# Six stages on one core: the first loads and splits of the two last stages moved into the stages before them

## The chip, the core and the metric

The kernel runs on one core of a Trainium2 chip. A core has TensorE (PE, matrix products and transposes into PSUM), VectorE (DVE), ScalarE (ACT), GpSimd (POOL) and SyncE (SP), which only issues transfers here. They run programs of their own and meet at semaphores. The time is that of the whole program on the device, in microseconds (us), lower is better. For each of several runs there is one number; the profile is of one further execution.

## The reference

It is a decoder of two layers on x of 8 sequences x 256 rows x 256 channels, with six steps, each added to x and normalised over the channels. The three last ones are those that matter here:

```python
x = _layernorm(x + _L0_attn_ref(x, ...))        # stage gla
x = _layernorm(x + _L0_xattn_ref(x, ctx, ...))  # stage cross
x = _layernorm(x + _L0_ffn_ref(x, ...))         # stage experts
x = _layernorm(x + _L1_attn_ref(x, ...))        # stage rotary
x = _layernorm(x + _L1_xattn_ref(x, ctx, kept)) # stage memory
x = _layernorm(x + _L1_ffn_ref(x, ...))         # stage route

# _L1_xattn_ref: 1601 memory tokens per sequence are keys and values at once
scores = einsum('bsd,bmd->bsm', x, memory) / sqrt(256)
scores = where(mask, scores, -1e30)
out = einsum('bsm,bmd->bsd', softmax(scores), memory)   # 0 where no token is valid

# _L1_ffn_ref: 8 experts that share one MLP, top 2, at most 64 rows each
probs = softmax(x @ router_w.T);  top_p, top_i = top_k(probs, 2)
h = gelu(x_kept @ w1.T + b1) @ w2.T + b2       # w1 1024 x 256, w2 256 x 1024
out = sum over the kept picks of h * top_p
```

`_L1_attn_ref` is causal attention with 32 heads of 64 channels and rotary positions. All is f32.

## The kernel before

**Stages.** `build` runs six stage functions one after another. Each is a block with one program per engine; between two blocks all engines meet, and the semaphores of the stage are cleared by GpSimd. Rows go from stage to stage through DRAM. While one stage runs, a helper class may already load and split weights of a later one: `CrossEarly` during gla and `RotaryEarly` during experts; `memory_stage` and `routed_stage` have none before.

**Products.** An f32 product is made of three f16 passes: each operand is split into a high part (a cast on ScalarE) and a low part (a subtraction on VectorE or GpSimd), and TensorE adds hi x hi, hi x lo and lo x hi. Only transposes and route's logits are f32 on TensorE.

**Rotary** (`rotary_stage`) counts steps m, one for each of the 256 pairs of sequence and head, HEADS of them; every engine's program walks m from its first to its last with fixed distances: ScalarE makes the exponential of head m+1 and the high half of the turned probabilities of head m, VectorE the low half and the maxima, GpSimd splits outputs of four heads at a time (`split_outputs`) and SyncE turns them with transposing transfers.

**Memory** (`memory_stage`) treats 8 sequences of 1601 tokens in 16 units of 128 rows. The keys come in four chunks of 512, 512, 512 and 65 columns. A unit has four slots q; around slot q TensorE makes the scores of q+4, turns the probabilities of q-2 and mixes the values of q-4. ScalarE takes the exponential of a unit (L1989) and the high parts, among them `keys_hi` (L1974) and `values_hi` of the next sequence between the slots of this one; GpSimd turns the mask bytes into an additive f32 mask (`slots`, L1840) and makes the low parts of keys and values; VectorE makes masked maxima (L2047) and low parts of the probabilities. For the first sequence the keys are split ahead of the loop: by ScalarE in `keys_hi(0, j)` and by VectorE in `first_keys_lo`. SyncE issues for each sequence rows (L1795), keys (L1798), mask (L1802), values (L1806, L1808), two sequences ahead.

**Route** (`routed_stage`) loads 8 sequences of rows and its weights; TensorE turns x of sequence i (`turn`, L2796) and makes the router's logits (`logits`, L2805: products with 8 columns) one sequence later, then the hidden products (`hidden`, L2817; q counts 8 parts f for each of 4 pairs of sequences, three PSUM banks in turn), and after the first 8 of them the down products. ScalarE copies the turned x twice (f32 and high part), splits w1 (`weights_hi`, L2873) and w2 (L2898), takes the softmax's exponential and the gelu (L2880) with its high part (L2884). VectorE makes the low parts (`weights_lo`, L2913) and the picks.

## Time and profile before

| | |
|---|---|
| median of 3 runs | 3105.64 us (3103.76 to 3105.76) |
| the profiled execution | 3106.02 us, of which 3104.2 us are the profile's span |
| busy share: PE, DVE, ACT, POOL | 92%, 71%, 59%, 62% |
| rotary | from 2207.15 on (first issue of its rows) |
| memory | from 2771.35 on |
| route | from 2980.73 on |

Times in the trace are counted from the start of the span. PE, DVE, ACT and POOL are the four computing engines, SPq is SyncE's queue. Idle time of an engine stands in brackets in its timeline, with what ended it; PEclk is the granted clock of TensorE as a share of full speed.

### The profile page before, as it was taken

To read this page: it belongs to the slowest core of one execution; us is meant where nothing else is said; L and a number is where in the kernel's file an instruction comes from. 1 tells how busy PE (TensorE), PEld (TensorE's weight loads), DVE (VectorE), ACT (ScalarE), POOL (GpSimd) and SP (SyncE) were. 2 spreads that over 40 slices of the span, in tenths; PEclk is the share of its full clock that TensorE was granted. 3 is DMA by queue.
4 is the path that set the end of the run, shared out by engine and by line. 5 is a ranking of instruction groups with operands and counts; after the bars stand their busy time and mean duration, and the time that the engine had idled before them with its cause. 6 is when DMAs were issued, how large, how long until landed. Compare 5 with 4: busy or idle time off the path is not lost. (4 is left out here: it accounts for less than half of the span.)

```text
span 3104.2 us, 64985 instructions
## 1 busy us (share of the span) xinstructions
PE 2841.3 (92%) x21844; PEld 2007.9 (65%) x21844; DVE 2199.3 (71%) x6549; ACT 1831.1 (59%) x4198; POOL 1920.8 (62%) x1834
## 2 busy tenths in 40 slices
PE   7889989989989989989999989958699999968979
PEld 6747757757757757757757757736366667745666
DVE  4567777767767767767767767735588888865646
ACT  6746646646646646646646646536377777755643
POOL 2358768768768768768768667604466666628711
PEclk8999999999999999999999999979899999989979
DMA  4017627627627627627627626531255444544420
GB/s 147 28 28 141 106 52 141 110 45 142 110 44 144 110 43 143 111 42 143 112 43 142 116 39 120 104 119 32 51 83 88 92 86 90 86 136 155 156 67 28
DMA packets 794888, 293.15 MB, mean 94 GB/s; under 512 B 720945, under 2 KB 768569, under 8 KB 794557
## 3 DMA queue, kind: packets, MB, share of 16 engines
q1 hardware_dynamic: 794558, 288.98, 46.6%
q8 instruction: 179, 2.93, 0.4%
q14 instruction: 151, 1.23, 0.1%
HBM read 100.13 MB, written 12.58 MB: 36 GB/s over the span
## 5 line engine op out<-in xcount | busy, mean ns | idle before, releaser
L1042 PE MATMUL ps<-cross_pT_sb,cross_v_sb 128*128 128x256 f16 (+1 forms) x4992 | 701.0, 273 | 4.6 <-DVE cross_pT_sb L1257 4.6
L1144 ACT ACTIVATE cross_sc_sb<-cross_sc_sb,cross_nmx_sb 128x1024 f32<-128x1024 f32 (+1 forms) x512 | 493.6, 964 | 201.3 <-DVE cross_nmx_sb L1282 199.1
L892 POOL TENSOR_TENSOR cross_stage_sb<-cross_sc_sb,cross_stage_sb 128x1024 f16<-128x1024 f32 x256 | 545.5, 2131 | 20.5
L1042 PEld LDWEIGHTS ps<-cross_pT_sb,cross_v_sb 128*128 128x128 f16 (+1 forms) x4992 | 471.5, 98 | 120.2 <-DVE cross_pT_sb L1257 5.9
L1277 DVE CUSTOM_DVE_ANT_0 cross_sc_sb<-ps,cross_mask_sb,cross_nm_sb 128x512 f32<-128x512 f32 (+1 forms) x768 | 451.8, 588 | 58.0 <-PE ps L1004 56.3
L890 POOL CAST cross_stage_sb<-cross_sc_sb 128x1024 f16<-128x1024 f32 x256 | 265.3, 1036 | 344.8 <-ACT cross_sc_sb L1144 344.1
L1257 DVE TENSOR_TENSOR cross_pT_sb<-ps,cross_pT_sb 128x512 f16<-128x512 f32 (+1 forms) x512 | 248.9, 486 | 159.3 <-ACT cross_pT_sb L1127 159.3
L1004 PE MATMUL ps<-cross_kT_lo_sb,cross_qT_hi_sb 128*128 128x512 f16 (+1 forms) x1024 | 342.6, 335 | 0.0
L1004 PE MATMUL ps<-cross_kT_hi_sb,cross_qT_hi_sb 128*128 128x512 f16 (+1 forms) x1024 | 340.7, 334 | 0.8 <-DVE cross_nm_sb L1277 0.8
L1004 PE MATMUL ps<-cross_kT_hi_sb,cross_qT_lo_sb 128*128 128x512 f16 (+1 forms) x1024 | 341.2, 333 | 0.0
L1127 ACT CAST cross_pT_sb<-ps 128x512 f16<-128x512 f32 (+1 forms) x512 | 212.2, 414 | 119.4 <-PE ps L1013 119.3
L2558 ACT ACTIVATE rotary_sc_sb<-rotary_sc_sb,rotary_nm_sb 128x128 f32<-128x128 f32 (+1 forms) x512 | 228.1, 449 | 41.7 <-DVE rotary_nm_sb L2625 40.1
L1013 PE MATMUL ps<-ident,cross_sc_sb 128*128 128x128 f32 (+1 forms) x1280 | 223.9, 273 | 11.7 <-DVE cross_v_sb L1249 10.2
L1013 PEld LDWEIGHTS ps<-ident,cross_sc_sb 128*128 128x128 f32 (+1 forms) x1280 | 159.8, 140 | 79.9 <-issue 21.7
L1277 DVE CUSTOM_DVE_ANT_0 cross_sc_sb<-ps,cross_mask_sb 128x512 f32<-128x512 f32 x256 | 176.9, 691 | 17.6 <-PE ps L1004 16.0
L2363 POOL TENSOR_TENSOR rotary_rot_sb<-rotary_byc_sb,rotary_bys_sb 128x512 f32<-128x512 f32 x80 | 101.7, 1271 | 132.5 <-DVE rotary_bys_sb L2615 132.5
L874 POOL TENSOR_TENSOR cross_rr_sb<-cross_rr_sb,neg_half 128x4 f32<-128x4 f32 x168 | 173.8, 1034 | 14.0
L2566 ACT ACTIVATE rotary_pT_hi_sb<-ps 128x384 f16<-128x384 f32 x256 | 123.0, 480 | 77.2 <-PE ps L2481 77.1
L2625 DVE CUSTOM_DVE_ANT_0 rotary_sc_sb<-ps,rotary_cm_sb 128x128 f32<-128x128 f32 (+1 forms) x512 | 160.0, 350 | 5.1 <-PE ps L2472 5.1
L2481 PE MATMUL ps<-ident,rotary_sc_sb 128*128 128x128 f32 x768 | 134.8, 285 | 29.8 <-ACT rotary_sc_sb L2558 26.1
L1004 PEld LDWEIGHTS ps<-cross_kT_hi_sb,cross_qT_lo_sb 128*128 128x128 f16 x1024 | 100.7, 98 | 91.6 <-issue 0.9
L2630 DVE SCALAR_TENSOR_TENSOR rotary_pT_lo_sb<-ps,rotary_pT_hi_sb 128x384 f16<-128x384 f32 x256 | 141.1, 551 | 19.8 <-ACT rotary_pT_hi_sb L2566 17.9
(426 smaller groups left out, 7375.6 us busy)
## 6 DMA issues: line engine op xcount, KB each, us to landing
cross_bq_sb<-x_bq SPq DMA_DIRECT2D x64, 256.0 KB, 3.9
memory_c_in_sb<-ctxT SPq DMA_DIRECT2D x8, 1601.0 KB, 7.0
cross_c_in_sb<-ctxT SPq DMA_DIRECT2D x24, 512.0 KB, 5.8
memory_v_in_sb<-ctx SPq DMA_DIRECT2D x8, 1536.0 KB
cross_mask_sb<-mask SPq DMA_DIRECT2D x45, 256.0 KB, 3.2
cross_pT_sb<-cross_stage_sb SPq DMA_TRANSPOSE x512, 3.2
cross_wq_in_sb<-x_wq SPq DMA_DIRECT2D x4, 512.0 KB, 8.8
cross_wo_in_sb<-x_wo SPq DMA_DIRECT2D x4, 512.0 KB, 9.9
```

Source lines behind the costliest of these rows:

```text
L874: pool.tensor_tensor(rr[0:m, x % 4, :], rr[0:m, x % 4, :], k.neg_half[0:m, 0:NKV], ALU.pow)\
L890: pool.tensor_copy(hi, p).then_inc(split_hi, 1)
L892: pool.tensor_tensor(lo, p, hi, ALU.subtract).then_inc(split_lo, 1)
L1004: last = pe.matmul(out[:, 0:w], qT[u % 2][q][:, (n % G) * P:(n % G + 1) * P], kT[kk][:, g, e0:e0 + w], start=q + kk == 0, stop=q == 1)
L1013: last = pe.transpose(t_bank(x)[0:rows[e], (e % G) * P:(e % G + 1) * P], sc[n % 3][:, e * P:e * P + rows[e]], ident[:])
L1042: last = pe.matmul(ps[:, OB[m % 2], 0:2 * P], v[vv][0:rows[e], e, g * HD:(g + 1) * HD], pT(m % 2, pp, e)[0:rows[e]].rearrange("p g s -> p ...
L1127: act.copy(pT_p[m % 2][0][0:r, G * j - DT:G * j - DT + ne, n % 2, :], t_bank(x)[0:r, 0:ne * P].rearrange("p (e s) -> p e s", e=ne)).then_i ...
L1144: act.activation(piece, piece, ACT.Exp, bias=nmx[:, n % 3:n % 3 + 1], scale=-1.0, accum_out=sums[:, n, part:part + 1]).then_inc(exp_done i ...
L1257: dve.tensor_tensor(lo, t_bank(x)[0:r, 0:ne * P].rearrange("p (e s) -> p e s", e=ne), hi, ALU.subtract)\
L1277: dve.tensor_tensor_reduce(sc[n % 3][:, e0:e0 + w], s_bank(x)[:, 0:w], mask[:, e0:e0 + w], -1.0, 3.0e38 if c == 0 else nm[:, n % 3, c - 1: ...
L2558: last = act.activation(part, part, ACT.Exp, bias=nm[:, m % 4, st:st + 1], scale=-1.0, accum_out=sums[:, n, st:st + 1])
L2625: dve.tensor_tensor_reduce(sc[m % 4][:, a:b], ps[:, SCB[m % 2], a:b], cm[:, a:b], -SCALE, 3.0e38, ALU.add, ALU.min, nm[:, m % 4, st:st + 1 ...
```

## The change

The first keys, mask and rows of memory are loaded and split during rotary, and route's weights are loaded and w1 split during memory.

- `MemoryEarly`, made before the experts' stage. Its `loads` (keys of sequence 0, 1601 KB, and their mask, 200 KB) are issued by SyncE right behind `load(1)` at the start of rotary, its `load_x0` at m = 54 behind a wait for the first sequence's store. Its `hi` runs on ScalarE as the last thing of the steps m = 233, 238, 243, 248 and its `lo` on GpSimd as the last thing of m = 234, 239, 244, 249.
- In memory, SyncE starts with the values of sequence 0, and `first_keys_lo` and the four `keys_hi(0, j)` are gone.
- `RouteEarly`, made before memory. Its `loads` (w1 in two halves, the router, b1, w2, 2060 KB in all) are issued in memory ahead of the loads of sequence 2; `rows_in` for sequences 0 to 6 stands where their stores have landed; `hi` (two ScalarE operations for each half of w1: the high part and a scaled copy in place) goes into the slots 1 and 3 of unit 14, `lo` onto GpSimd in the last sequence.
- In route only the rows of sequence 7 and b2 are loaded. The order of turnings, logits and hidden products changes; the splits of w1 are gone.
- `RotaryEarly` makes its bias in place, without a buffer of its own. At the two boundaries GpSimd clears the semaphores in two instructions instead of one.

```diff
+class MemoryEarly:
+    def loads(self, sp):
+        sp.dma_start(self.c_in[:], one(self.ctxT, 0).rearrange("(c p) e -> p c e", p=P)).then_inc(self.c_loaded, 16)
+        sp.dma_start(self.m8[:], one(self.mask_in, 0).partition_broadcast(P)).then_inc(self.m_loaded, 16)
+
+    def hi(self, act, c):
+        e0, w = self.chunks[c]
+        act.wait_ge(self.c_loaded, 16)
+        act.copy(self.c_p[0][:, :, e0:e0 + w], self.c_in[:, :, e0:e0 + w]).then_inc(self.hi_made, 1)
+
+    def lo(self, pool, c):
+        e0, w = self.chunks[c]
+        pool.wait_ge(self.hi_made, c + 1)
+        for dc in range(DC):
+            last = pool.tensor_tensor(self.c_p[1][:, dc, e0:e0 + w], self.c_in[:, dc, e0:e0 + w],
+                                      self.c_p[0][:, dc, e0:e0 + w], ALU.subtract)
+        last.then_inc(self.lo_made, 1)
...
@@ memory_stage, SyncE
-            load(0)
-            keys(0)
-            mask(0)
             values(0)
             load(1)
             keys(1)
             mask(1)
             values(1)
+            later.loads(sp)
...
+                if i >= 2:
+                    sp.wait_ge(s.xo_stored, 16 * i)
+                    later.rows_in(sp, i - 2)
                 if i >= 1:
                     s.store_x(sp, i - 1)
...
@@ memory_stage, GpSimd
+                if i == B - 1 and r in (3, 5):
+                    later.lo(pool, (r - 3) // 2)
@@ memory_stage, ScalarE
-            keys_hi(0, 0)
             x_hi(0)
-            for j in range(1, NC):
-                keys_hi(0, j)
...
+                    elif n == NH - ST and j in (1, 3):
+                        later.hi(act, j // 2)
@@ memory_stage, VectorE
-            first_keys_lo(0)
             x_lo(0)
-            for j in range(1, NC):
-                first_keys_lo(j)
@@ rotary_stage
+    KEYS_AT = [HEADS - 22 + 5 * c for c in range(len(later.chunks))]
...
             load(1)
+            later.loads(sp)
...
+                if sequence_at(m, NH + RES_LAG + 12) == 0:
+                    sp.wait_ge(s.xo_stored, 16 * 2)
+                    later.load_x0(sp, s.x_out)
...
+                if m in KEYS_AT:
+                    later.lo(pool, KEYS_AT.index(m))
...
+                if m + 1 in KEYS_AT:
+                    later.hi(act, KEYS_AT.index(m + 1))
...
+class RouteEarly:
+    def hi(self, act, h):
+        f = self.halves[h]
+        act.wait_ge(self.w1_loaded[h], 16)
+        act.activation(self.w1_p[0][:, :, f], self.w1_in[:, :, f], ACT.Copy, scale=self.WSCALE)
+        act.activation(self.w1_in[:, :, f], self.w1_in[:, :, f], ACT.Copy, scale=self.WSCALE).then_inc(self.hi_made, 1)
...
@@ routed_stage, TensorE
             def hidden(p, f):
                 q = FC * p + f
-                if p == 0 and f % (FC // 2) == 0:
-                    pe.wait_ge(w1_ready, f // (FC // 2) + 1)
+                if f == 0:
+                    pe.wait_ge(xT_lo, 2 * (p + 1))
...
             for i in range(B):
                 turn(i)
-                if i == 1:
-                    pe.wait_ge(small_loaded, 16 * 3)
-                if i >= 1:
-                    logits(i - 1)
-            logits(B - 1)
+                if i >= 4:
+                    logits(i - 4)
             pe.wait_ge(const_ready, 1)
-            pe.wait_ge(xT_lo, B)
             for q in range(QS + FC):
                 p, f = divmod(q, FC)
                 if p < PAIRS:
                     hidden(p, f)
+                if q == HBANKS - 1:
+                    for i in range(B - 4, B):
+                        logits(i)
@@ routed_stage, ScalarE and VectorE
-            weights_hi(0)
-            weights_hi(1)
...
-            weights_lo(0)
...
-            weights_lo(1)
```

TensorE at the start of route before: turnings (L2796) and logits (L2805) in pairs, then the hidden products (L2817).

```order
L2796 MATMUL ps<-ident,route_x_all_sb 128x128 x8
L2805 MATMUL ps<-route_rw_sb,route_xT_sb 128x8 x4
L2796 MATMUL ps<-ident,route_x_all_sb 128x128 x4
L2805 MATMUL ps<-route_rw_sb,route_xT_sb 128x8 x4
...
L2805 MATMUL ps<-route_rw_sb,route_xT_sb 128x8 x4
L2796 MATMUL ps<-ident,route_x_all_sb 128x128 x4
L2805 MATMUL ps<-route_rw_sb,route_xT_sb 128x8 x8
L2817 MATMUL ps<-route_xT_hi_sb,route_w_hi_sb 128x512
L2817 MATMUL ps<-route_xT_lo_sb,route_w_hi_sb 128x512
L2817 MATMUL ps<-route_xT_hi_sb,route_w_lo_sb 128x512
```

And after, with turnings at L2888, logits at L2897 and hidden products at L2909:

```order
L2888 MATMUL ps<-ident,route_x_all_sb 128x128 x20
L2897 MATMUL ps<-route_rw_sb,route_xT_sb 128x8 x4
L2888 MATMUL ps<-ident,route_x_all_sb 128x128 x4
L2897 MATMUL ps<-route_rw_sb,route_xT_sb 128x8 x4
...
L2888 MATMUL ps<-ident,route_x_all_sb 128x128 x4
L2897 MATMUL ps<-route_rw_sb,route_xT_sb 128x8 x4
L2909 MATMUL ps<-route_xT_hi_sb,route_w_hi_sb 128x512
L2909 MATMUL ps<-route_xT_lo_sb,route_w_hi_sb 128x512
L2909 MATMUL ps<-route_xT_hi_sb,route_w_lo_sb 128x512
...
L2909 MATMUL ps<-route_xT_hi_sb,route_w_lo_sb 128x512
L2897 MATMUL ps<-route_rw_sb,route_xT_sb 128x8 x16
```

Five turnings stand ahead of the first logits, three hidden products (18 matmuls) ahead of the logits of sequences 4 to 7, which then come in one piece.

ScalarE in the last sequence of memory before, from the exponential of unit 14 (the 1601-column rows; `pT_hi` are high parts of turned probabilities):

```order
L1989 ACTIVATE memory_sc_sb,memory_sums_sb<-memory_sc_sb,memory_nm_sb 128x1601
L1999 ACTIVATE memory_pT_hi_sb<-ps 65x128
L1999 ACTIVATE memory_pT_hi_sb<-ps 128x512 x3
L1989 ACTIVATE memory_sc_sb,memory_sums_sb<-memory_sc_sb,memory_nm_sb 128x1601
L1999 ACTIVATE memory_pT_hi_sb<-ps 65x128
L1999 ACTIVATE memory_pT_hi_sb<-ps 128x512 x3
L1999 ACTIVATE memory_pT_hi_sb<-ps 65x128
```

And after:

```order
L2044 ACTIVATE memory_sc_sb,memory_sums_sb<-memory_sc_sb,memory_nm_sb 128x1601
L2054 ACTIVATE memory_pT_hi_sb<-ps 65x128
L2793 ACTIVATE route_w_hi_sb<-route_w_in_sb 128x2x512
L2794 ACTIVATE route_w_in_sb<-route_w_in_sb 128x2x512
L2054 ACTIVATE memory_pT_hi_sb<-ps 128x512 x2
L2793 ACTIVATE route_w_hi_sb<-route_w_in_sb 128x2x512
L2794 ACTIVATE route_w_in_sb<-route_w_in_sb 128x2x512
L2054 ACTIVATE memory_pT_hi_sb<-ps 128x512
L2044 ACTIVATE memory_sc_sb,memory_sums_sb<-memory_sc_sb,memory_nm_sb 128x1601
L2054 ACTIVATE memory_pT_hi_sb<-ps 65x128
L2054 ACTIVATE memory_pT_hi_sb<-ps 128x512 x3
```

Between the exponentials of unit 14 and of the last unit there are now twice two operations on w1.

SyncE at the start of memory before (`xb`, `xr`, `xc` rows, `c_in` keys, `m` mask, `v_in` values):

```order
L1795 DMA memory_xb_sb<-rows 128x2x256
L1798 DMA memory_c_in_sb<-ctxT 128x2x1601
L1802 DMA memory_m_sb<-kept 128x1601
L1806 DMA memory_v_in_sb<-ctx 128x12x256
L1808 DMA memory_v_in_sb<-ctx 65x256
L1795 DMA memory_xr_sb<-rows 128x2x256
L1798 DMA memory_c_in_sb<-ctxT 128x2x1601
L1802 DMA memory_m_sb<-kept 128x1601
L1806 DMA memory_v_in_sb<-ctx 128x12x256
L1808 DMA memory_v_in_sb<-ctx 65x256
L1795 DMA memory_xc_sb<-rows 128x2x256
L1798 DMA memory_c_in_sb<-ctxT 128x2x1601
```

And after:

```order
L1851 DMA memory_v_in_sb<-ctx 128x12x256
L1853 DMA memory_v_in_sb<-ctx 65x256
L1840 DMA memory_xr_sb<-rows 128x2x256
L1843 DMA memory_c_in_sb<-ctxT 128x2x1601
L1847 DMA memory_m_sb<-kept 128x1601
L1851 DMA memory_v_in_sb<-ctx 128x12x256
L1853 DMA memory_v_in_sb<-ctx 65x256
L2779 DMA route_w_in_sb<-m_w 128x2x512 x2
L2780 DMA route_rw_sb<-m_router 128x2x8
L2781 DMA route_b_sb<-m_b 128x8
L2782 DMA route_w_in_sb<-m_w 128x8x256
L1840 DMA memory_xb_sb<-rows 128x2x256
```

The first three transfers are gone, and route's four stand between those of sequences 1 and 2.

## Rows read from the trace of the kernel before

**Rows 1.** Timeline of SyncE's queue, entry to memory: start, us, queue, line, operation.
```profile
2771.35 0.36 SPq L1795 DMA_DIRECT2D memory_xb_sb<-rows  x1
...
2778.41 2.50 SPq L1798 DMA_DIRECT2D memory_c_in_sb<-ctxT  x1
```

**Rows 2.** Timeline of PE, entry to memory; in brackets idle time before and its releaser.
```profile
2774.06 1.12 PE L1905 MATMUL ps<-ident,memory_xb_sb 128*128 128x128 f32 x4 [10.44 <-DMA memory_xb_sb<-rows]
2781.80 0.61 PE L1920 MATMUL ps<-memory_c_hi_sb,memory_xT_hi_sb 128*128 128x512 f16 x1 [6.62 <-DVE memory_xT_lo_sb L2028]
```

**Rows 3.** Timeline of ACT: keys of sequence 1, exp(0), keys of sequence 2.
```profile
2790.77 1.05 ACT L1974 CAST memory_c_hi_sb<-memory_c_in_sb 128x1024 f16<-128x1024 f32 x1 [0.43 <-DMA memory_c_in_sb<-ctxT]
2791.72 1.63 ACT L1989 ACTIVATE memory_sc_sb<-memory_sc_sb,memory_nm_sb 128x1601 f32<-128x1601 f32 x1
...
2814.19 1.04 ACT L1974 CAST memory_c_hi_sb<-memory_c_in_sb 128x1024 f16<-128x1024 f32 x1
```

**Rows 4.** Timeline of POOL: the mask op of sequence 1.
```profile
2791.37 1.53 POOL L1840 TENSOR_SCALAR memory_am_sb<-memory_m_sb 128x1601 f32<-128x1601 uint8 x1 [8.67 <-DMA memory_m_sb<-kept]
```

**Rows 5.** Windows in memory: stretch, length, busy PE, PEld, DVE, ACT, POOL, PEclk, DMA, GB/s.
```profile
2777.60:2779.60 2.00, 0.00 (x0) 0.00 (x0) 0.00 (x0) 0.77 (x1) 0.00 (x0) 0.50 0.53 127
2779.60:2791.40 11.80, 9.56 (x40) 4.03 (x40) 8.99 (x16) 5.02 (x8) 1.57 (x2) 0.71 1.06 372
...
2791.40:2830.80 39.40, 32.77 (x232) 22.59 (x233) 18.21 (x48) 26.89 (x40) 38.47 (x45) 0.96 0.49 169
```

**Rows 6.** Chain that ended last, entry to route: start, us, what.
```profile
2980.78 0.36 SPq L2754
...
2985.79 5.64 DMA route_b_sb<-m_b
...
2993.35 0.95 PE ps L2796 x4
2994.29 1.51 PE ps L2805 x8
...
3019.63 5.35 PE ps L2817 x24
```

**Rows 7.** Windows at route's start, columns as in rows 5.
```profile
2991.40:3010.00 18.60, 18.30 (x88) 18.21 (x88) 5.50 (x9) 8.34 (x14) 0.00 (x0) 0.50 0.25 89
3010.10:3014.80 4.70, 4.70 (x12) 1.63 (x13) 4.32 (x14) 2.20 (x4) 0.00 (x0) 0.50 0.00 0
3014.80:3019.00 4.20, 4.20 (x20) 1.76 (x18) 2.45 (x8) 4.20 (x7) 0.00 (x0) 0.97 0.00 0
```

**Rows 8.** Timeline of ACT in route: w1's split, softmax's exp, table load, gelu's split.
```profile
3007.55 2.02 ACT L2873 ACTIVATE route_w_hi_sb<-route_w_in_sb 128x1024 f16<-128x1024 f32 x2
3010.84 0.31 ACT L2892 ACTIVATE route_lgs_sb<-route_lgs_sb 128x128 f32<-128x128 f32 x1 [1.27 <-DVE route_lgs_sb L2996]
3012.90 1.28 ACT L2880 ACT_TABLE_LOAD   x1 [1.75 <-PE ps L2817]
...
3014.78 0.68 ACT L2884 ACTIVATE route_hT_hi_sb<-ps,route_b_sb 128x512 f16<-128x512 f32 x1
```

**Rows 9.** Window in rotary's last heads, columns as in rows 5.
```profile
2730.00:2740.00 10.00, 8.91 (x126) 8.03 (x124) 8.60 (x39) 9.44 (x37) 3.54 (x4) 1.00 0.23 55
```

**Rows 10.** Timeline of ACT in rotary's last heads: its longest idle time.
```profile
2726.64 0.40 ACT L2558 ACTIVATE rotary_sc_sb<-rotary_sc_sb,rotary_nm_sb 128x128 f32<-128x128 f32 x1 [2.49 <-DVE rotary_nm_sb L2625]
```

**Rows 11.** Timeline of SyncE's queue, rotary's start and its first transposes.
```profile
2207.15 0.37 SPq L2315 DMA_DIRECT2D rotary_xb_sb<-rows  x1
2218.66 3.44 SPq L2328 DMA_TRANSPOSE rotary_kT_sb<-rotary_split_sb  x2
```

**Rows 12.** Timeline of ACT, before the last unit of memory.
```profile
2963.26 0.60 ACT L1999 ACTIVATE memory_pT_hi_sb<-ps 128x512 f16<-128x512 f32 x1 [2.45 <-PE ps L1930]
2964.22 0.60 ACT L1999 ACTIVATE memory_pT_hi_sb<-ps 128x512 f16<-128x512 f32 x1 [0.36 <-PE ps L1930]
```

**Rows 13.** Timeline of PE, turning of the last unit of memory.
```profile
2966.74 0.60 PE L1930 MATMUL ps<-ident,memory_sc_sb 128*128 128x128 f32 x4
```

More of the change, by code:

```diff
@@ L2218, in lo @@
         if what[0] == "b":
[L2219 removed]
+            pool.tensor_tensor(self.bias[:], self.b_in[:], self.bias[:], ALU.add).then_inc(self.lo_made, 1)
             return
@@ L2747, in routed_stage @@
     all_e = lambda t_: t_[:].unsqueeze(2).to_broadcast([P, NT, E])
-    halves = [slice(h * HALF, (h + 1) * HALF) for h in range(2)]
     with nc.Block() as block:
@@ L3095, in build @@
             if n == 2:
+                memory_early = MemoryEarly(k, ap["ctxT"], ap["kept"])
                 early = RotaryEarly(k, *[ap[name] for name in STAGES[3][1]])
-            stage(k, rows, after, *([early] if n < 4 else []), *[ap[name] for name in names])
+            if n == 4:
+                early = RouteEarly(k, after, *[ap[name] for name in STAGES[5][1]])
+            parts = {3: [early, memory_early], 4: [memory_early, early]}.get(n, [early]) if n > 1 else [early]
+            stage(k, rows, after, *parts, *[ap[name] for name in names])
+            if n == 4:
+                early.staging.close()
             rows = after
+        early.ctx.close()
+        memory_early.ctx.close()
 def kernel(**inputs):
```

136 lines of the change are left out of this document (85 added, 51 removed).

## The prediction, made before the changed kernel had been run

> **What bounds the kernel now.** The page gives TensorE 92% of the span, but the change touches none of the long loops; it touches the two places where TensorE stands still between stages, and the last heads and last units before them. So I read, in this order: SyncE's queue and each engine's rows at the entry to memory, the windows of the same stretch, the chain that ended last through the entry to route, the windows there, and the ends of rotary and memory. What to see:
>
> *Entry to memory.* The first transfer is issued at 2771.35 [rows 1]. TensorE turns x at 2774.06 (1.12 us) and then waits 6.62 us, its scores starting at 2781.80 [rows 2], 10.45 us after that issue. But it is not the last wait of this entry. ScalarE's exp(0) stands behind the first cast of the keys of sequence 1, which waits for their transfer until 2790.77 [rows 3], and GpSimd's mask op for sequence 1 waits until 2791.37 [rows 4]. From there to 2830.80 GpSimd is busy 38.47 of 39.40 us [rows 5]: nothing earlier on TensorE helps unless these two landings are earlier too. The DMA windows show how they queue: 372 GB/s from 2779.60, with a dip to 127 in the two us before [rows 5].
>
> *Entry to route.* The chain runs through SyncE's issues from 2980.78 and the landing of a small bias tile at 2991.43 (5.64 us from 2985.79) [rows 6], then through turnings (0.95 us each, eight in all) and logits (1.51 each, eight) and a last wait for the split of w1, to the first hidden product at 3010.10 [rows 7], 29.3 us after 2980.78, and through ScalarE's gelu to the hidden product at 3019.63 [rows 6]. TensorE ran all of the stretch 2991.40 to 3010.00 at a granted clock of 0.50, although busy 18.30 of 18.60 us; in 3010.10 to 3014.80 still at 0.50, twelve products in 4.70 us; from 3014.80 at 0.97, twenty in 4.20 [rows 7].
>
> **The change, part by part.** The sum is made against the profiled execution, 3106.02 us (3104.2 of span); the median of the runs shown is 3105.64, 0.4 less.
>
> 1. *Memory's first keys, mask and rows.* Ahead of the transfer of the keys of sequence 1 there are now 256 (rows) + 1601 (keys) + 200 (mask) = 2057 KB fewer, which at 372 GB/s is 5.5 to 5.7 us. If the dip to 127 GB/s, 2.00 us long, goes as well, another 2.00 x (1 - 127/372) = 1.3: 7.0. TensorE's own path gets shorter by more: turning at once, 1.12 [rows 2], the two halves of the turned x some 0.6 to 0.7 each, as a split of that size in route takes 0.68 [rows 8], and 0.2 of semaphores, so scores at 2.7 us instead of 10.45, 7.7 earlier; that is the ceiling. The landings come last, so I take 6.4, between 5.7 and 7.0, with 7.7 as the far end. ScalarE's four casts and VectorE's four subtractions of keys 0 vanish here, but beside the wait for the landing, so I count nothing more.
>
> 2. *The same work inside rotary.* Four ScalarE casts at steps m = 233, 238, 243, 248: three of 1.05 us (2.02 us for two of this size in [rows 8]) and one of some 0.2. ScalarE is busy 9.44 of 10.00 us there [rows 9], so little hides them. The first falls where ScalarE next waits 2.49 us for VectorE [rows 10] and is absorbed. The second and third cost what the idle share does not cover: 1.05 x 0.944 = 1.0 as an upper end, 0.5 if it is partly covered by the waits of four heads (10.00 - 9.44 = 0.56 per 10 us). I take 0.75 each and 0.2 for the last: **+1.7**, with 0.5 and 3.3 (three whole casts and 0.2) as ends. The GpSimd halves (two subtractions a piece) go beside 3.54 us of other GpSimd work in 10.00 [rows 9] and are counted at nothing; an output split queued behind one of them comes later, and whoever waits for that is inside the 3.3. SyncE's two large loads go in front of rotary's first transposes, issued 11.5 us after rotary's start [rows 11]. 1801 KB at 372 GB/s is 4.8 us, so they should have landed; if they take the 12.4 us from issue (2778.41) to landing (2790.77) that the keys of sequence 1 took [rows 1, 3], are issued after rotary's own first ones, some 0.9 in, and the transposes queue behind them, it is 13.3 - 11.5: 0 to +1.8. I take 0. x_0's load waits for a store long done.
>
> 3. *Route's w1 split in memory's last sequence.* Four ScalarE activations of 128x1024, 2.02 us per pair [rows 8], behind slots 1 and 3 of unit 14. The first pair falls where ScalarE waits anyway, 2.45 us for TensorE. The second stands ahead of the exponential of unit 15, with an idle of 0.36 us before the copy in front of it [rows 12], and TensorE goes into turning its result with no idle before [rows 13]. So the last unit comes 2.02 - 0.36 = 1.7 late at most, less what semaphores and the turning's own slack swallow: **+1.4**, between 0.2 and 1.7. GpSimd's two subtractions have nobody behind them but the small sums of the last unit, which wait for ScalarE longer.
>
> 4. *Entry to route.* The issues and the bias landing leave the chain. Only the rows of sequence 7 are loaded there, long before their turning. The first hidden product now follows eight turnings and four logits: 8 x 0.95 + 4 x 1.51 + 0.2 = 13.8 us after the stage's start, against 29.3. Then come three hidden products (18 matmuls). At half clock a dozen takes 4.70 us, the remaining six at full clock 6 x 0.215 = 1.3 (20 in 4.20 at 0.97 is 0.21 each, rounded up): 19.9. Four logits at full clock are half of 4 x 1.51, 3.0: 22.9. The rest of the path is not TensorE's. VectorE's copy, maximum and subtraction are 1.27, the exponential 0.31, the table load 1.28, and the gelu of the first tile and its split 1.26 [rows 8]: 27.0, against 3015.46 - 2980.78 = 34.7. That would be 7.7. TensorE stands 4 us over this chain, and after a stop its clock was half before [rows 7]; up to 0.7 of the six products behind it is lost. So **-7.2**. Ends: 3.1, if the clock stays at half right through, 13.8 + 18 x 0.43 + 6.0 + 4.1 = 31.6 (0.43 is twice 0.215), so 34.7 - 31.6; and 7.7.
>
>  What the row shows about the clock: TensorE was busy 98% of 18.6 us with turnings and logits and the clock stayed at 0.50, 1.2 GHz; it went to 0.97, near 2.4 GHz, once a dozen hidden products had run [rows 7]. I let it rise the same way after, with a dozen of them. The Trainium skill, TensorE: Matmul & The Clock Gate, section Part 1: The HAM clock gate, says that sustained matmul activity takes the engine from half to full clock. By that rule the clock would have risen during the turning already; in this trace it did not, the measurement decides, and the rule stays as a small rival, B.
>
> 5. *Boundaries.* GpSimd clears one more run of semaphores at two boundaries. Its price alone is not in this trace; it is an added instruction, so no gain, and a transfer's issue, 0.36 [rows 6], is the nearest row for something an engine's queue does alone: 0 to 0.5, I take **+0.2**. The waits on weights that route loses are inside the difference of point 4.
>
> Sum: -6.4 + 1.7 + 1.4 - 7.2 + 0.2 = **-10.3**; profile 3106.02 - 10.3 = 3095.7, against the median 3105.64 it is 3095.4. The best ends give -7.7 + 0.5 + 0.2 - 7.7 + 0 = -14.7, the worst -5.7 + 3.3 + 1.7 - 3.1 + 0.5 = -3.3 (and +1.8 if rotary's start is hit as well).
>
> **The rivals.**
> *A: the clock stays low in route.* The logits set between hidden products keep it at half, so 3.1 instead of 7.2: 3095.4 + 4.1 = 3099.5. For it: with the logits it stayed at half for 18.6 us, and it was full only behind twelve hidden products. Against: eighteen of these now stand in a row.
> *B: the clock rises while turning.* Then 13.8 shrinks to 8 or so, about 6 us more, 3089.4. Against it stand the 18.60 us at 0.50 [rows 7]. The Trainium skill's rule above would bring this.
> *C: rotary's end pays in full.* Three whole casts and rotary's start delayed: 3.3 + 1.8 instead of 1.7, 3095.4 + 3.4 = 3098.8. For it: ScalarE at 94% there. Against: TensorE is busy 8.91 and VectorE 8.60 of the same 10.00 [rows 9], so that idle time of one is spent while another works, and a late cast is caught up in it.
> *D, slower than before: route's weights block sequence 2.* 2.1 MB of w1 and w2 now stand ahead of the rows and keys of sequence 2 in SyncE's queue. What must land before the keys of sequence 2 is 1601 (values 0), 256, 1601, 200, 1601 (sequence 1), 2060 (route), 256 and 1601 KB (sequence 2), 9.2 MB, at 360 GB/s 25.5 us, and some 2 to the first landing: about 2799.3. Their cast began at 2814.19 [rows 3], 6.4 less is 2807.8: 8.5 us to spare, and the rival decides from there on. The last 3917 KB of it take 10.9 us at 360 GB/s; at 127, the rate of the dip [rows 5], 30.8, which is 19.9 more, 11.4 late, 3106.8; at 100 GB/s 39.2, 19.8 late, 3115.2, slower. Below 109 GB/s it passes 3111.8. For it: the one stretch at 127, whose cause no row gives. Against: the 11.80 us at 372 GB/s of the same entry [rows 5].
> *E: the entry's gain does not reach the steady run.* The landings come earlier, but GpSimd, with 0.93 us of idle time in 39.40, is not what the first two sequences wait for, since VectorE's and ScalarE's parts keep their distances; half of the 6.4 is eaten later: 3098.6. For it: TensorE was idle 6.6 us in the same 39.40 [rows 5], more than GpSimd. Against: an engine busy at 98% passes a late start straight on.
>
> **How the numbers follow.** Forecast 0.55; A 0.12; B 0.05; C 0.10; D 0.04; E 0.09; the remaining 0.05 for two of A, C and E at once (3102). A measurement of this kernel tells a change apart from none at 0.2%, 6.2 us: faster is under 3099.4, slower over 3111.8. The forecast's own spread, B, and half of each of A, C and E lie under 3099.4: 0.52 + 0.05 + 0.06 + 0.07 + 0.07 = 0.77; slower is D and what is unnamed beside it, 0.05; 0.18 is the rest. The range runs from 3090.5, short of B, to 3102, which takes in the sum of A and another.
>
> **What would show it.** In the profile after: memory's first scores some 2.7 us after the first issue, GpSimd's second mask op some 6.4 us earlier after that issue than before, and GpSimd then as busy; in route, turnings without a wait for a landing, first hidden product about 13.8 us after the stage's start, the clock up within the hidden products, and TensorE idle some 4 us before hidden product 3; ScalarE's heads spaced wider by about 0.8 at the second and third cast, and TensorE waiting some 1.4 us once for the exponential of unit 15. Wrong it would be if the keys of sequence 1 land later than 14 us after the first issue, if the keys of sequence 2 are waited for, or if rotary's first transposes start later than 11.5 us after its start.

## The result, and the profile after

| | before | after |
|---|---|---|
| median | 3105.53 us (5 runs, 3103.76 to 3105.76) | 3088.57 us (5 runs, 3079.99 to 3093.89) |
| ratio | | 0.994, 95% interval 0.9927 to 0.9953 |
| profiled execution | 3106.02 us, span 3104.2 | 3079.99 us, span 3078.2 |

The change is faster by 17 us (0.6%), where 10.3 were forecast, and 3088.57 lies under the range of 3090.5 to 3102.0. The runs after spread over 14 us, and the profiled one is the fastest of them. So a difference of two traces is not yet the effect. I cut the traces at the first instruction of each stage (for experts at the issue of its rows, for memory and route at GpSimd's first memset or the first issue). In us, for two traces before and three after:

| trace | to the first transpose of cross | cross from there | experts | rotary | memory | route | span |
|---|---|---|---|---|---|---|---|
| before | 221.9 | 1811.3 | 174.0 | 564.2 | 209.4 | 123.4 | 3104.2 |
| before_again | 217.0 | 1811.2 | 176.8 | 564.3 | 209.2 | 123.8 | 3102.3 |
| after | 217.3 | 1811.0 | 173.9 | 564.9 | 202.3 | 108.9 | 3078.2 |
| after_again | 218.4 | 1812.6 | 174.7 | 565.9 | 203.7 | 110.5 | 3085.8 |
| after_third | 222.1 | 1811.4 | 174.0 | 565.0 | 202.3 | 108.8 | 3083.6 |

Of the 26.0 us between the traces of before and after, 5.0 lie in stages that the change does not touch; the first of them varies by 4.9 in the kernel before as well. The change's own part is rotary +0.7, memory -7.1, route -14.6, together -21.0. In after_again, whose profiled execution is also the median of its five runs, it is +1.7, -5.7 and -12.9, together -16.9, close to the difference of the medians.

The entry to memory, which answers to [rows 1 to 4]: the stage's first issue, on SyncE's queue,

```profile
2767.08 0.38 SPq L1851 DMA_DIRECT2D memory_v_in_sb<-ctx  x1
```

TensorE,

```profile
2767.12 1.08 PE L1959 MATMUL ps<-ident,memory_x_sb 128*128 128x128 f32 x4 [8.01 <-PEq L104]
2769.61 0.61 PE L1975 MATMUL ps<-memory_c_hi_sb,memory_xT_hi_sb 128*128 128x512 f16 x1 [1.41 <-DVE memory_xT_lo_sb L2082]
```

ScalarE (the first keys of sequence 1, the exponential of unit 0, the first keys of sequence 2),

```profile
2779.05 1.05 ACT L2029 CAST memory_c_hi_sb<-memory_c_in_sb 128x1024 f16<-128x1024 f32 x1 [0.81 <-DMA memory_c_in_sb<-ctxT]
2780.00 1.63 ACT L2044 ACTIVATE memory_sc_sb<-memory_sc_sb,memory_nm_sb 128x1601 f32<-128x1601 f32 x1
...
2806.53 1.04 ACT L2029 CAST memory_c_hi_sb<-memory_c_in_sb 128x1024 f16<-128x1024 f32 x1
```

and GpSimd's mask op of sequences 1 and 2 (that of sequence 0 starts with the stage):

```profile
2781.00 1.53 POOL L1891 TENSOR_SCALAR memory_am_sb<-memory_m_sb 128x1601 f32<-128x1601 uint8 x1 [12.31 <-DMA memory_m_sb<-kept]
...
2806.37 1.53 POOL L1891 TENSOR_SCALAR memory_am_sb<-memory_m_sb 128x1601 f32<-128x1601 uint8 x1
```

Scores begin 2.5 us after the stage's start, against 10.4. The keys of sequence 1 are still waited for (0.81 us) and land 12.0 us after the first issue, against 19.4; the exponential of unit 0 begins at 12.9 instead of 20.4, GpSimd's second mask op, which waits 12.31 us for its bytes, at 13.9 instead of 20.0. The keys of sequence 2, behind route's 2060 KB in the queue, were not waited for: their cast has no idle time in front. Rival D did not come. The two windows across that entry (columns as in [rows 5]) have no dip in the transfers any more, 368 GB/s up to the landing, and GpSimd is as busy behind it as before, 38.47 us of 39.40:

```profile
2771.08:2779.05 7.97, 7.97 (x37) 3.50 (x35) 3.90 (x11) 1.53 (x3) 0.00 (x0) 0.79 1.07 368
...
2781.03:2820.43 39.40, 33.75 (x232) 23.04 (x233) 17.46 (x46) 25.54 (x39) 38.47 (x45) 0.91 0.65 227
```

The entry to route, the chain that ended last, which answers to [rows 6, 8]:

```profile
2969.39 3.82 PE ps L2888 x20
2973.21 0.79 PE ps L2897 x8
2974.00 0.49 PE ps L2888 x4
...
2977.85 3.90 PE ps L2909 x18
2981.75 3.48 PE ps L2897 x32
...
2986.63 1.28 ACT L2967
...
2988.61 0.59 ACT route_hT_hi_sb L2971
...
2989.25 9.70 PE ps L2909 x36
```

and the windows, which answer to [rows 7] (columns as in [rows 5]):

```profile
2969.38:2973.20 3.82, 3.81 (x23) 3.82 (x23) 1.29 (x2) 2.69 (x6) 1.01 (x6) 0.61 0.39 103
2973.20:2977.85 4.65, 4.65 (x46) 4.60 (x45) 2.25 (x5) 3.56 (x7) 0.00 (x0) 1.00 0.01 4
2977.85:2981.75 3.90, 3.90 (x21) 1.91 (x19) 1.30 (x2) 1.07 (x2) 0.00 (x0) 1.00 0.00 0
```

No landing and no weight is waited for, as forecast. But TensorE's clock, 0.50 through all the turnings and logits before, comes up within the first twenty turnings here and is 1.00 in the pairs and in the hidden products. The first hidden product is 8.5 us after the start, not 13.8, and the first split of a gelu ends at 19.9 us, not 27.0 (before: 34.7). TensorE stands idle for 4.0 us ahead of the fourth hidden product, as forecast.

### The profile page after: what moved, and what is told of

Its sections match the earlier page's. It is cut to its first block and busy times, and to the rows that moved or that the text cites. A ratio compares the mean times of both kernels' runs of the same rounds, so it can differ in the third digit from the quotient of the medians.

```text
span 3078.2 us, 64997 instructions
## 1 busy us (share of the span) xinstructions
PE 2829.1 (92%) x21844; PEld 1999.6 (65%) x21844; DVE 2193.1 (71%) x6543; ACT 1832.6 (60%) x4200; POOL 1932.1 (63%) x1844
## 5 line engine op out<-in xcount | busy, mean ns | idle before, releaser
L1013 PEld LDWEIGHTS ps<-ident,cross_sc_sb 128*128 128x128 f32 (+1 forms) x1280 | 160.3, 141 | 78.3 <-issue 20.4
L1277 DVE CUSTOM_DVE_ANT_0 cross_sc_sb<-ps,cross_mask_sb 128x512 f32<-128x512 f32 x256 | 176.8, 691 | 16.8 <-PE ps L1004 15.9
L2685 DVE SCALAR_TENSOR_TENSOR rotary_pT_lo_sb<-ps,rotary_pT_hi_sb 128x384 f16<-128x384 f32 x256 | 141.0, 551 | 21.1 <-ACT rotary_pT_hi_sb L2619 19.4
```

Source lines behind the costliest of these rows:

```text
L1013: last = pe.transpose(t_bank(x)[0:rows[e], (e % G) * P:(e % G + 1) * P], sc[n % 3][:, e * P:e * P + rows[e]], ident[:])
L1277: dve.tensor_tensor_reduce(sc[n % 3][:, e0:e0 + w], s_bank(x)[:, 0:w], mask[:, e0:e0 + w], -1.0, 3.0e38 if c == 0 else nm[:, n % 3, c - 1: ...
```

## The experiments

Where "route" or "memory" has a length below, it is cut as in the table above, from the one trace of that kernel.

**The changed kernel and the kernel before again**, unaltered.

> The changed kernel once more, unaltered, for its spread (3079.99 to 3093.89 in five runs) and a second trace. Theory 1 (the clock): the entry to route now has two courses, with the turnings at full clock after the first few (first hidden product some 8.5 us after the stage's start) or at half throughout (some 13.8 us), so the runs lie between 3080 and 3094 again, and a slower profiled run shows a lower granted clock within the first 30 us of route. Theory 2 (earlier stages): the spread comes from the stages that the change does not touch, and then route takes the same time from its start to the end in both traces, within 1 us.

> The kernel before, unaltered. If the 4.5 us by which the changed kernel's first stage was shorter in its trace is chance, this kernel has the same range: its runs should spread by several us too, and a second trace should start the second stage at another time than 221.9 us (first transpose). If the first stage is steady for this program, its start agrees within 0.5 us and all runs lie at 3104 to 3106.

Measured: after_again 3087.46 us (3082.49 to 3093.72), before_again 3105.52 (3104.0 to 3106.42), ratio of the latter to the 27 other runs of before 1.0003 (0.9994 to 1.0012). Both theories hold in part. In after_again the clock rose later, 5.2 us after route's start, in the logits just behind the twenty turnings, and route took 1.6 us more; but rotary and memory also took 0.9 and 1.4 more. The first stage of the kernel before varies by 4.9 us and experts by 2.8.

**The two parts alone.**

```
 memory_part: MemoryEarly and its uses in rotary and memory, no RouteEarly
 route_part:  RouteEarly, its uses in memory, routed_stage as after; no MemoryEarly
```

> Only memory's part of the change: first keys, mask and rows loaded and split during rotary; route as before. By the two traces rotary should be 0.8 us longer and memory some 8.5 us shorter (7.1 with route's w1 split in it, which I priced at 1.4): 3098. By the prediction's own terms it would be -6.4 + 1.7 + 0.1, 3101. The rival that the two parts only pay together gives 3105.

> Only route's part: w1 split and rows loaded during memory, route's new order; memory's first sequence as before. By the two traces route is 14.6 us shorter and memory's end 1.4 longer: 3092.5 where the clock rises in the turnings, 3099 where it stays at half there (7.7 by the chain of waits). The prediction's terms give -7.2 + 1.4 + 0.1, 3100. If route's transfers hinder sequence 2 it is over 3101.

Measured: memory_part 3098.61 us (3093.86 to 3100.68; ratio 0.9977, 0.9968 to 0.9986), as the traces said; memory 202.2 and rotary 564.8, so the entry gives 7.2 and rotary takes back 0.6. route_part 3099.29 us (3093.64 to 3102.99; 0.9981, 0.9972 to 0.999), which is the number given for a clock that stays at half (3099), not the 3092.5. Its first trace has route at 110.4 and memory at 211.4, but that execution is the fastest of its eleven, 3093.64. What the others do, the next run shows. The two medians give 6.6 and 6.0, together 12.6, and both parts at once 17 to 18.

**Two more traces.**

> Route's part alone once more, for one more trace: its eleven times lie between 3093.6 and 3103.0, and the trace at hand is the fastest. If the clock in the turnings makes the spread, a trace of 3098 or more shows 0.50 for 10 us or more from route's start and a first hidden product after 12 us or more, against 8.5 here; if it is elsewhere, route takes 110.4 us again.

> The changed kernel once more, for a third trace. Same test: route's length against its clock in the first 14 us (108.9 and 110.5 us so far), and the other stages' lengths against those of the traces at hand (rotary 564.9 and 565.9, memory 202.3 and 203.7).

Measured: route_part_2 3099.03 us, after_third 3085.34. The windows of route_part_2 from route's start (2982.20) on:

```profile
2982.20:2986.70 4.50, 4.49 (x22) 4.50 (x22) 1.68 (x3) 3.03 (x6) 1.02 (x6) 0.50 0.26 87
2986.70:2995.59 8.89, 8.89 (x46) 8.84 (x45) 2.47 (x4) 3.22 (x6) 0.00 (x0) 0.50 0.01 2
2995.59:3000.84 5.25, 5.25 (x21) 2.24 (x19) 0.69 (x1) 1.07 (x2) 0.00 (x0) 0.75 0.00 0
```

These are the 20 turnings, the pairs, and the first three hidden products: 0.50 until within the latter, first hidden product at 13.3 us, route 115.1 us. This is the course that I had forecast, in the same program that took 110.4 us in its other trace. So the clock's course at this place differs from run to run and is worth 4.7 to 6.2 us. after_third has route at 108.8 again.

**The order of turnings and logits.**

```diff
 old_order
             for i in range(B):
                 turn(i)
-                if i >= 4:
-                    logits(i - 4)
+                if i >= 1:
+                    logits(i - 1)
+            logits(B - 1)
...
-                if q == HBANKS - 1:
-                    for i in range(B - 4, B):
-                        logits(i)
 block16
-                if i >= 4:
-                    logits(i - 4)
+                if i >= 3:
+                    logits(i - 3)
```

> The changed kernel, but TensorE takes turnings and logits in pairs, as before the change, and all logits ahead of the hidden products; loads and the split of w1 stay early. Theory 1 (the unbroken run of 20 turnings is what brings the clock up): it stays at 0.50 through the pairs, 8 x (0.95 + 1.51) = 19.7 us to the last logits, some 24 to the first gelu's split, against 19.9 and 21.4 in the two traces of the changed kernel: 3 us longer in a trace and hardly any spread below that. Rival (the clock rises because the engine no longer stands still for the bias tile among the first turnings, in whatever order): it rises some 4 us in here as well, the last logits end at some 13 us, and the time equals the changed kernel's or is 1 to 3 us below.

> The changed kernel with logits one sequence earlier, so that 16 turnings in a row stand ahead of the first logits, not 20. The clock rose 3.7 to 4.9 us after the start in four traces of five with 20 turnings (4.5 us at half clock), never with blocks of 4. Theory (the unbroken turnings bring it up, and 20 are just enough): 16 of them last 3.6 us at half and are mostly not enough: route 114 to 116 us, first hidden product after 13 us or more, median 3090 to 3093. Rival (the length does not matter): as the changed kernel, 108.8 to 110.5 in most traces.

Measured: old_order 3088.29 us (3086.66 to 3090.7; ratio 0.9944, 0.993 to 0.9958), route 114.2; block16 3094.57 (3093.57 to 3098.22; 0.9966, 0.9954 to 0.9978), route 117.1, both above what was expected of it. The window of old_order with all its turnings and logits,

```profile
2971.42:2991.49 20.07, 20.07 (x97) 19.81 (x98) 5.61 (x9) 8.49 (x16) 1.01 (x6) 0.50 0.07 20
```

and those of block16 (16 turnings; the rest and the pairs; the first hidden products):

```profile
2975.97:2979.60 3.63, 3.62 (x18) 3.63 (x18) 1.10 (x2) 2.50 (x6) 1.01 (x6) 0.50 0.36 112
2979.60:2990.95 11.35, 11.35 (x58) 11.30 (x57) 3.74 (x6) 4.83 (x10) 0.00 (x0) 0.50 0.00 0
2990.95:2996.80 5.85, 5.85 (x21) 2.40 (x19) 0.77 (x2) 1.07 (x2) 0.00 (x0) 0.67 0.00 0
```

Both are at 0.50 up to the hidden products, and block16 never has the fast course: its fastest run, 3093.57, is about as slow as the slowest of the changed kernel, 3093.89. The rival that only the standstill at the bias tile had kept the clock down is out: old_order has no standstill and stays at 0.50 for 20.07 us. In these traces, then, it is the row of 20 turnings without a logits product between them that goes with the early rise, and 16 were not enough; in route_part_2 20 were not either. The Trainium skill, TensorE: Matmul & The Clock Gate, section Part 1: The HAM clock gate, says that sustained matmul activity takes the engine from half to full clock. The 20 turnings agree, mostly; old_order, busy for all of its 20.07 us at 0.50, does not, and the measurement decides.

ScalarE in old_order, from the table load to the splits of the first and second gelu:

```profile
2992.90 1.28 ACT L2965 ACT_TABLE_LOAD   x1
...
2994.78 0.68 ACT L2969 ACTIVATE route_hT_hi_sb<-ps,route_b_sb 128x512 f16<-128x512 f32 x1
2996.66 0.69 ACT L2965 ACTIVATE route_h_sb<-ps,route_b_sb 128x512 f32<-128x512 f32 x1 [1.20 <-PE ps L2909]
```

Its logits are all done at 20 us, so the exponential and the table load run beside the hidden products, and the first gelu's split ends at 24.1 us even at half clock, against 26.1 for the new order at half clock (route_part_2). The second gelu then waits 1.20 us for hidden products, and route as a whole is 0.9 us shorter (114.2 against 115.1). So at half clock the new order gains nothing over the old one, and it is 3.7 to 5.3 us ahead only where the clock comes up early. The five runs of old_order spread over 4.0 us, those of the changed kernel over 14 and 11, as its first theory has it. In the medians it shows no gain at all: 3088.29 with the old order, 3088.57 and 3087.46 with the new one. The single trace of old_order adds up to +0.9 in rotary, -5.8 in memory and -9.3 in route, together -14.2, and rotary began in it at 2202.7 us, where it began at 2207.2 and 2205.0 in the two traces before; which of its stages make a median 17 us under the kernel before, it does not show.

**Hidden products elsewhere.**

```
 logits_first: logits(4) to logits(7) right behind the loop of turnings
 hidden_block: hidden(0, 0..2) behind turn(4), then all logits
 hidden_mixed: hidden(0, 0) behind turn(4), hidden(0, 1) behind turn(6), hidden(0, 2) behind turn(7)'s pair
 one_early:    hidden(0, 0) behind turn(6), hidden(0, 1..2) behind all logits
 filler:
+            for n in range(8):
+                pe.matmul(h_bank(0), w1_p[0][:, 0, 0:P], w1_p[0][:, 1, 0:BANK], start=True, stop=True)
             for i in range(B):
                 turn(i)
```

> The changed kernel, but the logits of sequences 4 to 7 stand ahead of the first three hidden products. With the clock up after the first turnings, the logits end about 18 products x 0.215 = 3.9 us earlier, so exponential and table load come 3.9 us earlier and run beside the hidden products: the first gelu waits for whichever is later, and route is 1 to 4 us shorter. If the late hidden products were what held the clock up, it falls to 0.5 in the 16 logits and route is no shorter.

> The changed kernel with its first three hidden products right behind the first five turnings, ahead of all logits: the same instructions in another order. Theory (the clock follows what TensorE has just done, turnings and hidden products raise it, logits do not): it always comes up, by the middle of the 18 products, and stays up in the pairs behind them. Route then takes 109 to 111 us in every trace, none of the 115 us courses remain, and the median falls from 3088 to 3085 to 3087 with a smaller spread. Rival (the clock is chance): the spread of 3080 to 3094 and the median stay.

> The same with the three hidden products spread among the pairs (behind turnings 4 and 6 and before the last logits). By the theory the six products behind the 20 turnings are enough to bring the clock up in every run, and no stretch of logits is long enough to lose it before the last 16: route 108 to 110 us, median 3084 to 3087. If chance rules, as the changed kernel.

> The changed kernel with 8 more f16 products of 512 columns at the very start of route, whose result is overwritten: 3.4 us of added work at half clock. Theory: the clock is up in every run within 5 us of the start, so all 20 turnings are taken at 0.5 us per four (2.4 us, against 4.3 at half): route 109.5 to 111.5 in any trace, the runs' spread in route's part gone (3081 to 3090), median 3086 to 3088. Rival (chance): the spread stays and the median rises by the filler's 3.4 us to 3091.

> Towards a faster version: one hidden product between the last pairs (to keep the clock up), then the last four logits, and hidden products 1 and 2 behind them, beside the softmax's exponential and the table load that TensorE waits for anyway. 12 products of 0.215 leave the chain: 2.6 us. Route 106 to 108 us where the clock is up (108.8 to 110.5 for the changed kernel), median 3083 to 3086. If the clock falls in the 16 logits first, 2 us of that are given back.

Measured:

| | median | range | ratio (95%) | route in the trace |
|---|---|---|---|---|
| after_again | 3087.46 | 3082.49 to 3093.72 | 0.9945 (0.993 to 0.996) | 110.5 |
| logits_first | 3085.93 | 3083.93 to 3091.56 | 0.9936 (0.9922 to 0.995) | 107.9 |
| hidden_block | 3090.84 | 3090.07 to 3091.79 | 0.9948 (0.9935 to 0.996) | 114.4 |
| hidden_mixed | 3086.28 | 3080.01 to 3091.68 | 0.9932 (0.992 to 0.9944) | 110.7 |
| filler | 3089.61 | 3088.08 to 3095.0 | 0.9948 (0.9935 to 0.9962) | 113.3 |
| one_early | 3085.43 | 3084.91 to 3090.25 | 0.9936 (0.9922 to 0.9949) | 112.4 |

hidden_block missed: it has only one course, but the slow one. Its windows of the 18 hidden products and of everything from there to the last logits:

```profile
2978.38:2982.63 4.25, 4.25 (x21) 1.98 (x19) 0.38 (x1) 0.00 (x0) 0.00 (x0) 0.93 0.00 0
2982.63:2995.31 12.68, 12.67 (x76) 12.57 (x75) 3.54 (x6) 5.37 (x10) 0.00 (x0) 0.63 0.00 0
```

The clock came up, as expected, and went down again in the pairs and logits behind (0.63 over the stretch), which I had not expected: TensorE was busy for 12.67 of 12.68 us and its clock fell to half. It had come up 5.1 us after route's start, no earlier than in after_again (5.2), so the trace does not show that the hidden products raised it. In logits_first the clock falls in the last logits too, but hidden products 0 and 1 run beside ScalarE's table load, so that the second gelu follows them at once, and route is 0.9 to 2.5 us shorter than in the traces of the changed kernel, as expected:

```profile
2985.26 5.29 PE ps L2897 x40
2990.54 5.03 PE ps L2909 x12
...
2995.59 0.69 ACT route_h_sb L2966
```

Filler did not bring the clock up earlier: it rose 5.1 us after route's start, as without the added products, so that the first half of the turnings, which began 3.4 us late, still ran at half clock, and the fifth turning waited 0.28 us for the first one's low part. Its route is 113.3 us, 2 over what was expected, and its runs still spread over 7 us. hidden_mixed met its median (3084 to 3087), but its runs spread over 11.7 us, as widely as the changed kernel's, so the expectation of a clock that comes up in every run is not borne out. one_early had the clock at half until 12.8 us after route's start, behind its first hidden product, and lost it again in the logits 3.4 us later; its route is 112.4, where 106 to 108 was expected for a clock that is up, and it still has the lowest median. No interval of these is clear of the changed kernel's, so none of them is shown to be faster. block16 is slower: eight of the ten runs of the changed kernel lie under its fastest.

**The splits moved into rotary.**

```
 keys_in_memory: early.hi and lo of the first keys on ScalarE and VectorE at memory's start, not in rotary
 casts_doubled:
+        act.copy(self.c_p[1][:, :, e0:e0 + w], self.c_in[:, :, e0:e0 + w])
         act.copy(self.c_p[0][:, :, e0:e0 + w], self.c_in[:, :, e0:e0 + w]).then_inc(self.hi_made, 1)
```

> The changed kernel, but the first keys are only loaded during rotary and split in memory, as before by ScalarE and VectorE; rotary's last heads are as before the change. My prediction holds that the landings of sequence 1 bind the entry, not the splits: memory then stays at 202 to 204 us, or up to 1 more, and rotary goes back from 564.9 to 564.2. The rival that the split itself bounds the entry: 4 casts (3.3 us) and 4 subtractions (some 5) come first, and memory is 3 to 5 us longer.

> The changed kernel with each of the four casts of the keys in rotary's last heads done twice (the first into the low part's tile, which is overwritten). I had priced one set at 1.7 us; the traces show 0.7 more in rotary. If the rest of a set is hidden in ScalarE's waits, the second set costs more than the first, 1.5 to 3.3 us (3 x 1.05 + 0.2): rotary 566.4 to 568.2. If a set costs its 0.7 at any time: 565.6.

Measured: keys_in_memory 3092.56 us (3083.83 to 3098.33; 0.9949, 0.9934 to 0.9964), casts_doubled 3088.69 (3083.1 to 3095.69; 0.9942, 0.9929 to 0.9955). ScalarE at memory's entry in keys_in_memory:

```profile
2769.63 1.05 ACT L1773 CAST memory_c_hi_sb<-memory_c_in_sb 128x1024 f16<-128x1024 f32 x1 [3.63 <-PEq L104]
...
2771.26 2.19 ACT L1773 CAST memory_c_hi_sb<-memory_c_in_sb 128x1024 f16<-128x1024 f32 x3
...
2782.60 1.63 ACT L2049 ACTIVATE memory_sc_sb<-memory_sc_sb,memory_nm_sb 128x1601 f32<-128x1601 f32 x1
```

The four casts are done in the first 5 us, and the exponential of unit 0 begins 13.0 us after the stage's start, as with the early split (12.9): the landings bind, not the splits. Memory is 203.9, within 0.2 of after_again; rotary is back at 564.3. Its slower median I can't put down to this: its trace has route at 117.8, with the clock at half and then lost once more. casts_doubled's rotary is 568.2, 3.3 above the changed kernel's, and a second set costs the full 3 x 1.05 + 0.2, the upper end of what was expected. Its second pair of casts:

```profile
2730.34 1.04 ACT L1772 CAST memory_c_lo_sb<-memory_c_in_sb 128x1024 f16<-128x1024 f32 x1
2731.28 1.05 ACT L1773 CAST memory_c_hi_sb<-memory_c_in_sb 128x1024 f16<-128x1024 f32 x1
```

## Why the prediction was wrong, step by step

1. *Memory's entry, -6.4 forecast.* Right in mechanism and close in size: the second mask op came 6.1 us earlier (6.8 in after_again), the landing of the keys and the exponential of unit 0 7.4. The stage in memory_part, which has nothing else of the change in it, is 7.2 shorter, a little more than the 7.0 forecast for the case that the dip goes, and the dip is gone. The landings bound it, as keys_in_memory showed. Rival E did not come.
2. *The splits in rotary, +1.7.* Rotary is 0.7 longer (0.6 to 1.7 over the traces), of which the clearing at its end has 0.2 (point 5). In the kernel before, ScalarE waited 2.49 us where the first cast now goes [rows 10], and 0.50 us where the second one goes:

```profile
2738.48 0.40 ACT L2558 ACTIVATE rotary_sc_sb<-rotary_sc_sb,rotary_nm_sb 128x128 f32<-128x128 f32 x1 [0.50 <-DVE rotary_nm_sb L2625]
```

 After the change the first of these waits is 1.53 us and the second is gone; the next one, behind the third cast, is as long as it was:

```profile
2721.18 0.40 ACT L2611 ACTIVATE rotary_sc_sb<-rotary_sc_sb,rotary_nm_sb 128x128 f32<-128x128 f32 x1 [1.53 <-DVE rotary_nm_sb L2680]
...
2725.92 1.05 ACT L1772 CAST memory_c_hi_sb<-memory_c_in_sb 128x1024 f16<-128x1024 f32 x1
...
2733.19 1.04 ACT L1772 CAST memory_c_hi_sb<-memory_c_in_sb 128x1024 f16<-128x1024 f32 x1
...
2739.76 0.40 ACT L2611 ACTIVATE rotary_sc_sb<-rotary_sc_sb,rotary_nm_sb 128x128 f32<-128x128 f32 x1 [0.49 <-DVE rotary_nm_sb L2680]
```

 So most of the first set went into waits, and the second set (casts_doubled) found none left: it cost 3.3. The term of 1.7 was over-sized; where the rest of the third cast went, these rows do not show. Rotary's first transposes did not move, 11.43 us after its first issue against 11.51 [rows 11], in spite of the loads ahead of them:

```profile
2202.14 0.37 SPq L2361 DMA_DIRECT2D rotary_xb_sb<-rows  x1
...
2213.57 7.93 SPq L2374 DMA_TRANSPOSE rotary_kT_sb<-rotary_split_sb  x4
```

3. *w1's split, +1.4.* Right. ScalarE's second pair stands ahead of the last exponential. The exponentials of units 14 and 15 were 8.3 us apart before,

```profile
2956.52 1.63 ACT L1989 ACTIVATE memory_sc_sb<-memory_sc_sb,memory_nm_sb 128x1601 f32<-128x1601 f32 x1 [1.46 <-DVE memory_nm_sb L2047]
...
2964.82 1.63 ACT L1989 ACTIVATE memory_sc_sb<-memory_sc_sb,memory_nm_sb 128x1601 f32<-128x1601 f32 x1
```

 and are 9.6 us apart after,

```profile
2943.61 1.63 ACT L2044 ACTIVATE memory_sc_sb<-memory_sc_sb,memory_nm_sb 128x1601 f32<-128x1601 f32 x1 [1.46 <-DVE memory_nm_sb L2095]
...
2951.80 1.04 ACT L2794 ACTIVATE route_w_in_sb<-route_w_in_sb 128x1024 f32<-128x1024 f32 x1
...
2953.22 1.63 ACT L2044 ACTIVATE memory_sc_sb<-memory_sc_sb,memory_nm_sb 128x1601 f32<-128x1601 f32 x1
```

 and TensorE's turning of unit 15, which had no wait before [rows 13], waits for it:

```profile
2954.99 0.66 PE L1985 MATMUL ps<-ident,memory_sc_sb 128*128 128x128 f32 x4 [0.99 <-ACT memory_sc_sb L2044]
```

 From the exponential of unit 14 to route's start it is 25.7 us instead of 24.3, of which 0.25 are the clearing of point 5. The same distances stand in after_again and in route_part. That memory is nevertheless 7.1 shorter in after, as much as in memory_part without the split, goes with the clock in the middle of the stage: from 110 to 180 us after its start the granted clock is 0.98 on average in after and 0.95 in memory_part and in after_again. In after_again memory is 5.7 shorter, which is the 7.2 of the entry less the 1.4 of the split and its clearing.
4. *Route's entry, -7.2.* This is the step that failed. It measured -14.6 (after, after_third) and -12.9 (after_again) where the clock came up in the turnings or just behind them, and -8.4 where it did not (route_part_2, 115.1 against 123.4). My carrying over of the 0.50 from the trace before, to a new order of the same instructions, was wrong: rival B, at a chance of 0.05 and 3089.4, is the case that came, in all three traces of the changed kernel. Even in the slow course I was 1.2 short: the first gelu's split ended at 26.1, not 27.0.
5. *Boundaries, +0.2.* GpSimd's first memset waited 4.74 us for the clears instead of 4.52 in memory and 4.24 instead of 3.99 in route: +0.5, the upper end of what was given. It is contained in the lengths of the stages.

With route at its measured -14.6 in place of -7.2 and the smaller misses, +0.7 - 7.1 - 14.6 = -21.0, and with the slow course of route_part_2 some -15; the median of -17 lies between. In after_again, the trace at the median, route alone is 5.7 beyond its forecast, of the 6.6 by which the stages together are. Against this stands old_order, whose median is as low although its clock stayed at half in its trace. So the step is shown in the traces, but how much of the median's excess it makes is not.

One sum of the prediction does not come out: half of A, C and E is 0.06, 0.05 and 0.045, so that faster would be 0.73, not 0.77.

What stays open: what starts the early rise. It was there in after, after_again, after_third, route_part and logits_first, 3.0 to 5.2 us after route's start (the expectation of block16 has 3.7 to 4.9), and missing in route_part_2, keys_in_memory and one_early, all with the same 20 turnings; in casts_doubled it came and was lost again before the hidden products (route 113.7). The traces show one thing that goes with it. The clock falls at the end of memory, ahead of route's start, and it does so 1.6 to 3.8 us ahead in the traces where it rose again early, and 4.3 to 4.8 us ahead in the three where it did not. The last stretches before route's start in after_again and in route_part_2, the clock first full, then half:

```profile
2971.00:2973.60 2.60, 0.00 (x0) 0.00 (x0) 0.73 (x2) 0.00 (x0) 0.03 (x1) 1.00 0.29 101
2973.67:2975.30 1.63, 0.00 (x0) 0.03 (x1) 0.00 (x0) 0.00 (x0) 0.03 (x1) 0.50 0.00 0
```

```profile
2974.50:2977.70 3.20, 0.89 (x9) 0.54 (x6) 1.65 (x6) 0.00 (x0) 0.44 (x1) 1.00 0.18 64
2977.73:2982.20 4.47, 0.00 (x0) 0.02 (x1) 0.74 (x2) 0.00 (x0) 0.26 (x2) 0.50 0.17 59
```

In old_order and block16 it fell 1.7 and 1.6 us ahead, as in after_again, and did not rise early, so the order of the instructions counts as well. No experiment moved the moment of the fall alone, and hidden_mixed, with a fall 4.7 us ahead and hidden products behind its turnings, rose at 5.5 us. That route_part is slow in the median and the whole change is not would fit a different share of the two courses, but two traces of it don't show that.

## What to carry to other kernels

Where a change takes idle time or another kind of instruction from among TensorE's, don't carry the granted clock of the old trace over to the new order; price the entry at both clocks and put both in the range. Test a new order against the old one by itself: here the loads moved ahead carried the gain, and the new order alone moved no median. Before a stage is priced by the difference of two traces, cut both at the stage starts and look at the stages that the change doesn't touch: here they moved by up to 5 us by themselves. A cast put where an engine has waits costs less than its duration only until these waits are used up.

## What the runs showed that I had not expected

The clock fell to half while TensorE was continuously busy with the logits (hidden_block above), and stayed at half through 20.07 us of turnings and logits in old_order.

The long middle of memory has several courses as well. The same instructions in casts_doubled and after_again, a window within the stage in each:

```profile
2820.00:2870.00 50.00, 44.11 (x331) 31.97 (x330) 31.27 (x76) 30.21 (x46) 42.56 (x54) 0.97 0.52 173
```

```profile
2820.00:2870.00 50.00, 44.16 (x316) 31.18 (x315) 29.40 (x69) 28.41 (x44) 40.73 (x51) 0.93 0.53 167
```

The clock is 0.97 in the first and 0.93 in the second, there and in the 50 us behind, and memory takes 200.5 us in the one and 203.7 in the other. So casts_doubled got back in memory, in this trace, the 3.3 us that it lost in rotary, and its total did not show what its stage did. The traces of after and after_third lie between, with memory at 202.3.
